# Low-pass products of probabilities times v placed between the next step's first transposes

### What does this kernel compute?

```python
def _L0_xattn_ref(query, key, value, Wq, Wk, Wv, Wo):      # query: layernorm(x); key, value: ctx
    q = (query @ Wq).reshape(Bq, Sq, 16, 64).transpose(0, 2, 1, 3)
    k = (key @ Wk).reshape(Bq, Sq, 16, 64).transpose(0, 2, 1, 3)
    v = (value @ Wv).reshape(Bq, Sq, 16, 64).transpose(0, 2, 1, 3)
    local_mask = jnp.abs(idx[:, None] - idx[None, :]) > 128
    scores = jnp.einsum('bhqd,bhkd->bhqk', q, k) / jnp.sqrt(64.)
    attn = jax.nn.softmax(jnp.where(local_mask, -jnp.inf, scores), axis=-1)
    out = jnp.einsum('bhqk,bhkd->bhqd', attn, v)
    return out.transpose(0, 2, 1, 3).reshape(Bq, Sq, 1024) @ Wo

x = x + jnp.tanh(g_xattn[0]) * _L0_xattn_ref(_layernorm(x), ctx, ctx, Wq, Wk, Wv, Wo)
x = x + jnp.tanh(g_ffn[0]) * _L0_ffn_ref(_layernorm(x), W_r, W_k, W_v, mu_r, mu_k)
```

### What was edited?

In twelve steps (0 to 12 without 11) `times_v` ends after the high pass. The four products of its low pass are issued in the next step's first group of transposes, of the same head: transpose, product, transpose, product, and so on, eight instructions where there were four. The products' code moves to a function `key_tile`, as it was. VectorE's addition of the two halves of head 0, which waits for the low pass, moves behind the next step's first transposes; that of head 1 was there or later already.

```diff
+LOW_BETWEEN = [s for s in range(LAST - 2) if s != LAST_OF_FIRST]
...
-        behind = later and (unit[1] == 1 or unit[0] == LAST - 2)
+        behind = later and (unit[1] == 1 or unit[0] == LAST - 2 or unit[0] in LOW_BETWEEN)
         ADDS_AFTER.setdefault(later[0] if behind else at_unit, []).append(tuple(unit))
...
                     pe.wait_ge(normed, 8 * s + 2 * q + h + 1)
+                    between = g == 0 and s - 1 in LOW_BETWEEN
                     for j in range(n):
                         last = pe.transpose(tr_ps[h][:, j * P:(j + 1) * P],
                                             probs[:, h, (first + j) * P:(first + j + 1) * P], ident[:, :])
+                        if between and j < n - 1:
+                            key_tile(s - 1, h, LO, j)
                     last.then_inc(tr_full, 1)
+                    if between:
+                        key_tile(s - 1, h, LO, TILES - 1).then_inc(pv_full, 1)
+
+            def key_tile(s, h, part, k):
...
+                qs = KEYS_OF[k]
+                at_block = block_of(qs[0], k)
+                span = slice(at_block, at_block + 2 * (len(qs) - 1) + 1, 2)
...
+                left = v[b][:, k, head, :, :].rearrange("p a d -> p (a d)") if part == HI else v[b][:, k, head, HI, :]
+                to = out_ps[h][0:P if part == HI else HEAD, qs[0] * P:(qs[-1] + 1) * P]
+                return pe.matmul(to.rearrange("p (n m) -> p n m", m=P), left, pT[:, h, part, span, :],
+                                 start=(part, k) == (HI, 0), stop=(part, k) == (LO, TILES - 1), skip_group_check=True)
...
                 for part, done in ((HI, pv_low), (LO, pv_full)):
+                    if part == LO and s in LOW_BETWEEN:
+                        continue
                     for k in range(TILES):
...
-                        last = pe.matmul(to.rearrange("p (n m) -> p n m", m=P), left, pT[:, h, part, span, :],
-                                         start=(part, k) == (HI, 0), stop=(part, k) == (LO, TILES - 1), skip_group_check=True)
+                        last = key_tile(s, h, part, k)
                     last.then_inc(done, 1)
```

More of the change, by code:

```diff
@@ L632, in turn_probs @@
                                             probs[:, h, (first + j) * P:(first + j + 1) * P], ident[:, :])
+                        if between and j < n - 1:
+                            key_tile(s - 1, h, LO, j)
                     last.then_inc(tr_full, 1)
+                    if between:
+                        key_tile(s - 1, h, LO, TILES - 1).then_inc(pv_full, 1)
+            def key_tile(s, h, part, k):
+                pair, b = STEPS[s]
+                head = (2 * pair + h) % VH
+                qs = KEYS_OF[k]
+                at_block = block_of(qs[0], k)
+                span = slice(at_block, at_block + 2 * (len(qs) - 1) + 1, 2)
+                assert [block_of(q, k) for q in qs] == [at_block + 2 * n for n in range(len(qs))]
+                left = v[b][:, k, head, :, :].rearrange("p a d -> p (a d)") if part == HI else v[b][:, k, head, HI, :]
+                to = out_ps[h][0:P if part == HI else HEAD, qs[0] * P:(qs[-1] + 1) * P]
+                return pe.matmul(to.rearrange("p (n m) -> p n m", m=P), left, pT[:, h, part, span, :],
+                                 start=(part, k) == (HI, 0), stop=(part, k) == (LO, TILES - 1), skip_group_check=True)
             def times_v(s, h):
                 pair, b = STEPS[s]
-                head = (2 * pair + h) % VH
                 if 2 * s + h >= 2:
```

### Where does the old version spend its time?

How to read it: one execution, slowest core, us unless ns; L and a number is a source line. 1 busy time by engine, 2 the same in 40 slices (tenths; PEclk the granted TensorE clock), 3 DMA queues, 4 the chain that set the end, 5 groups by cost and what they waited for, 6 DMA issues and landing times.

```text
span 381.2 us, 6234 instructions; the slowest of 8 cores (377.6 to 381.2 us)
## 1 busy us (share of the span) xinstructions
PE 370.2 (97%) x1974; PEld 316.7 (83%) x1974; DVE 278.5 (73%) x688; ACT 235.2 (62%) x563; POOL 155.5 (41%) x217
## 2 busy tenths in 40 slices
PE   6799999999999999999999999999999999999996
PEld 4487888998899888888889988888888888888885
DVE  4577868777977798547377779797877987599514
ACT  4345358888888886645478888986656343733410
POOL 1341323465357444422206643855655556150000
PEclk9799999999999999999999999999999999999999
DMA  7943554346544665243314556375066110002003
GB/s 168 332 133 90 132 112 111 82 113 176 169 105 137 186 170 134 61 110 84 83 29 114 163 140 182 80 244 160 28 194 219 31 29 28 2 0 83 29 0 111
DMA packets 29424, 43.40 MB, mean 114 GB/s; under 512 B 4176, under 2 KB 10576, under 8 KB 29392
## 3 DMA queue, kind: packets, MB, share of 16 engines
q1 hardware_dynamic: 29392, 43.01, 41.1%
HBM read 20.98 MB, written 5.24 MB: 69 GB/s over the span
## 4 chain that ended last, share of the span: by engine, by line
PE 91%; DVE 3%; DMA 2%; POOL 1%; SPq 1%; issue 1%; ACT 1%; DVEq 0%; POOLq 0%
PE job L585 22%; PE job L674 11%; PE tr L631 9%; PE out L654 9%; PE score L682 9%; PE job L599 8%; PE out L682 8%; PE score L617 5%; PE score L620 5%; PE out L599 2%; DMA first_stage<-wv 2%; PE out L585 1%; PE tr L694 1%; SPq L428 1%; DVE first_xn L960 0%
## 5 line engine op out<-in xcount | busy, mean ns | idle before, releaser
L1184 POOL TENSOR_SCALAR probs<-probs,inv_sums 128x256 f32<-128x256 f32 (+1 forms) x128 | 68.2, 546 | 120.6 <-DVE inv_sums L977 120.6
L815 ACT ACTIVATE probs<-probs,neg_max 128x256 f32<-128x256 f32 (+1 forms) x128 | 70.9, 559 | 17.1 <-DVE neg_max L970 17.0
L970 DVE CUSTOM_DVE_ANT_0 probs<-score,band 128x256 f32<-128x256 f32 (+1 forms) x128 | 57.0, 482 | 2.9 <-PE score L620 2.0
L983 DVE TENSOR_TENSOR pT<-tr,pT 128x512 fp32r<-128x512 f32 (+1 forms) x96 | 53.1, 594 | 7.1 <-ACT pT L827 5.7
L585 PE MATMUL job<-ctxT,wqk 128*128 128x512 f32 x192 | 53.5, 412 | 2.1 <-ACT ctxT L801 1.0
L827 ACT ACTIVATE pT<-tr 128x512 fp32r<-128x512 f32 (+1 forms) x96 | 45.2, 521 | 15.4 <-PE tr L631 14.7
L585 PE MATMUL job<-xT,wqk 128*128 128x512 f32 x180 | 47.2, 399 | 0.0
L631 PE MATMUL tr<-ident,probs 128*128 128x128 f32 x320 | 43.3, 273 | 0.0
L585 PEld LDWEIGHTS job<-ctxT,wqk 128*128 128x128 f32 x192 | 33.9, 190 | 10.3 <-ACT ctxT L801 2.1
L654 PE MATMUL out<-pT,v 128*128 128x256 f32 (+3 forms) x256 | 42.4, 308 | 0.0
L599 PE MATMUL job<-wv_parts,ctxT 128*128 128x512 f32 x144 | 37.5, 410 | 2.3 <-POOL wv_parts L1159 1.5
(11 more groups left out here) (136 smaller groups left out, 625.8 us busy)
## 6 DMA issues: line engine op xcount, KB each, us to landing
k_twice<-k_hi SPq DMA_DIRECT2D x64, 128.0 KB, 3.1
q_stack<-q_parts SPq DMA_DIRECT2D x64, 128.0 KB, 2.3
heads<-out_sb SPq DMA_DIRECT2D x12, 256.0 KB, 3.7
heads_raw<-heads SPq DMA_DIRECT2D x8, 384.0 KB, 4.3
ring<-wk SPq DMA_DIRECT2D x9, 256.0 KB, 4.0
ring<-wq SPq DMA_DIRECT2D x9, 256.0 KB, 3.0
x<-x SPq DMA_DIRECT2D x8, 256.0 KB, 8.0
ring<-wo SPq DMA_DIRECT2D x8, 256.0 KB, 3.5
```

The costliest lines, as they stand in the source:

```text
L815: act.activation(probs[:, h, score_span(i)], probs[:, h, score_span(i)], ACT.Exp, bias=neg_max[:, c:c + 1], scale=-1.0, accum_out=sums[:, ...
L970: nc.vector.tensor_tensor_reduce(out=probs[:, h, score_span(i)], in0=score_ps[h][:, 0:n], in1=band[:, at_key:at_key + n], scale=-(HEAD ** ...
L983: dve.tensor_tensor(pT[:, h, LO, first:first + n, :], tr_ps[h][:, 0:n * P].rearrange("p (n m) -> p n m", m=P), pT[:, h, HI, first:first + ...
L1184: pool.tensor_scalar(probs[:, h, score_span(i)], probs[:, h, score_span(i)], inv_sums[:, c:c + 1], 1.0, ALU.mult, ALU.mult).then_inc(norme ...
```

### How fast was the old version?

| | us |
|---|---|
| median of 2 runs | 381.89 |
| the two runs | 381.10, 382.68 |
| the profiled execution | 382.93, with a span of 381.2 |
| spans of its eight cores | 377.6 to 381.2 |

### What was predicted before the run?

TensorE was taken as the bound, won or lost only in how closely its instructions follow each other. A gain of 4.2 us less 0.4 us gave 381.9 - 3.8 = 378.1 us, range 376.4 to 382.9.

### Faster or slower?

New time over old: 1.0129, so slower.

The changed kernel takes 386.67 us (median of seven, 386.11 to 387.45) against 381.68 us for the kernel before (six): a ratio of 1.0129, with a 95% interval of 1.0113 to 1.0145. It is 5.0 us slower, where 3.8 us faster was forecast. In some executions further down, of the kernel before too, one die ran at a lower granted clock and took 407 to 431 us; they are left out of every time and ratio.

A forecast was written before the change was run, and what follows sets the result against it.

The forecast's parts named there:

- A transpose should cost 65 ns once its load is hidden: Behind low-pass products, each of 96 transposes was to hide its weight load and fall from 109 to 65 ns.
- The 4.2 us of gain: On TensorE, 96 transposes alternating with low-pass products were each to give back 44 ns, 4.2 us in all.
- The doubt: At the alternating transposes: a float32 transpose may itself hold the array for 109 ns, hiding nothing; about one chance in three.
- The loss from later masks: Head 0's add, 0.68 us more ahead of the second scores' mask; with first transposes' already hidden loads, 0.4 us off.
- The rival: Transposes hold the array; switching, some 10 ns at 96 places, and later masks give 383 us; about one chance in three.

### Why was the prediction wrong?

**What bounds the kernel: right before the change, not after it.** The prediction took TensorE as the bound, as it was busy for all of 20.00 us in the stretch read. That told that no wait was exposed; it did not tell how near the next one was. In each attention step VectorE masks four groups of scores in turn, and TensorE can write a group of scores only when the mask of the group before is done; the third mask ended only 0.5 us ahead of the fourth scores.

**A transpose should cost 65 ns once its load is hidden: wrong, and the step that the gain rested on.** The price came from the number of its columns and from products in fp32r. With 96 pairs of a transpose and a low-pass product in place a transpose still cost 110 ns between products of 384 columns. With a plain product of the same 128 by 128 shape in its place the pair fell from 0.28 to 0.23 us, while eight plain products in a row cost 106 ns each. So a bare load of 128 columns does cost about 106 ns and a longer product does hide it, but the float32 transpose holds the array for 109 ns by itself, and there was nothing behind it to hide. The two costs are nearly the same in a row, which is why the row of eight could not tell them apart. The 4.2 us of gain did not exist. The Trainium skill, "TensorE: Matmul & The Clock Gate", section "LDWEIGHTS (loading the stationary operand)", puts a load at its number of columns over 1.2, in ns, so 107 for 128 columns; by that rule, the trace of the plain products agrees with 106. The same page of the Trainium skill, section "Back-to-back issue gap", puts an isolated product of 128 columns at 56 ns, and one in a stream with loads at 81. The plain product in alternation, at 50 to 60 ns, is near the first figure; in a row the trace shows 106 and not 81, and the transpose is at 109 in either place.

**The doubt was well founded, but not by the row that it named.** The prediction named the doubt: the transposes' product record is 272 ns, near that of 256 columns. It gave it a chance of one in three. That number in a row of eight does not tell a slow transpose from an exposed load: plain products of the same shape have a median record of 274 ns in a row of eight as well, and 221 in alternation. What does tell them apart is the first of each row, whose load is hidden behind a longer product. The first plain product has a record of 224 ns. The first transpose of a row has one like all others: the shortest of the 320 in the kernel before is 270 ns.

**The loss from later masks was put at a part of 0.4 us: mis-sized by more than ten times.** These waits are the main cause of the 5.0 us. Near 130 us a step, from its fourth scores to those of the next, grew from 12.45 us to 13.0 to 13.2, and the loads of the score products, which had waited 0.4 us for masks in all, waited 5.2 us, besides what the starts after a wait cost. Two parts of the change do it, and each does it alone:

- Head 0's add of 0.68 us, in which VectorE sums the two halves of its output, moves into the stretch in which VectorE has no slack, ahead of the first and second masks. Done alone in the kernel before, with TensorE's order untouched, this cost 0.68% (2.6 us), and the step took 12.70 us, with most of the waits at the third scores.
- Head 0's low pass, 0.59 us of TensorE work, no longer stands between the second and fourth scores, while VectorE takes 4.3 us from the second mask through k's low part and a transposed group to the third. TensorE then gets to the fourth scores before their bank is free. Done alone, with no alternation and with the add where VectorE is idle, this cost 0.53% (1.8 us by the medians), and the step took 12.73 us. The prediction did not see this part at all; it counted what was added to VectorE and not what cover was taken away.

Measured apart they add up to 1.2% of the 1.3%. With both adds and k's low part cut short on VectorE and TensorE's order as after the change, the time was 0.9976 of the kernel before and the step 12.44 us: the new order costs TensorE nothing that can be seen when the masks come in time. With only head 1's low pass alternating, which leaves head 0's cover and add as they were, the time was 0.9995 of before.

**The rival, 383 us by a switching cost and later masks: right in its sign and in that the transpose itself holds the array, wrong in the size and most of its reason.** It made nearly all of its loss of some 1 us out of 10 ns at each of 96 places. Such a cost did not show: with the eight products ahead of the eight transposes, so that nothing alternates, the kernel took as long as with alternation (1.0142 of before against 1.0129).

**A wait costs more than its length.** After the wait the first score products stand without a hidden load, so the pair takes 0.34 us where it takes 0.24. Where the alternating transposes come behind such a wait, the load of the first of them starts 0.2 us late as well; the profile puts 2.2 us in ten places down to "issue" there. The kernels that have both the alternation and the waits show it; with the waits but no alternation no load of a transpose does, and with the alternation but VectorE's work cut only one. It has a price of its own. With the change in place and head 0's add cut short a step took 12.90 us and the kernel 0.88% more than before. With head 0's low pass moved but nothing alternating, and the same wait of 0.27 us, they were 12.73 us and 0.53%. The 0.17 us between them is about the late start. In the full change it is not seen in the time: with no alternation, and so no late start, the score loads waited 7.5 us for masks in place of 5.2, and the kernel was no faster. How the late start comes about was not tried.

### What carries over to other kernels?

That an engine is busy all the time tells nothing of how near the next wait is: before moving work on it, read for each semaphore wait in the stretch how long ahead it is satisfied, and compare that with what is taken away in front of it. Work that moves past a wait is lost as cover, even if its amount stays the same. And before hiding a weight load, find out whether the load or the product sets the distance: look at the record of a product whose load is hidden, such as the first behind a longer product, beside one of a known cost. A record in a row of equals can be the same for both.

### What did the runs show of the hardware?

A transpose of a 128x128 float32 block costs 109 ns whether it follows another transpose or a product of 384 columns, and has a product record of 272 ns, where a plain fp32r product of the same shape costs 50 to 60 ns with its load hidden and 106 ns in a row, with records of 221 and 274 ns (medians of eight). The transpose's load record is shorter, 140 ns against 188 for the plain product's.

Alternating two kinds of products that write to different PSUM banks, with loads of 128 and 64 columns and operands of float32 and fp32r, cost nothing that can be seen where no wait stood ahead of it: with VectorE's work cut short eight such pairs took 2.05 us (129.74 to 131.79, the next job's start), the sum of 0.87 us for the transposes and twice 0.59 for the low passes.
